# Gathering table rows channel-major in halves of the TensorE array, with similarities spread by small matmuls

### What does this kernel compute?

```python
# layer 0: clustering, per image, head (8) and quadrant (4) of 64 x 64 pixels
y = Wp @ gn(x) + bp                      # 512 channels: 32 point + 32 value per head
center = mean of y over 8 x 8 blocks     # 64 centres
sim = sigmoid(alpha * cos(x_point, c_point) + beta)
mv, idx = sim.max(centres), sim.argmax(centres)
agg = cat_c.at[idx].add(mv[:, None] * cat_x)      # values, and a column of ones
agg = agg[:, :-1] / agg[:, -1:]
disp = mv[:, None] * agg[idx]            # the gathered row of each pixel, times its similarity
x = x + Wm @ disp + bm
# layer 1: a gate per channel from the trace of a DCT of gn(x)
x = x + gn(x) * sigmoid(w2 @ relu(w1 @ y))
```

### What was edited?

The gather swaps the operands of its matmuls: the table is the stationary side (128 rows by 64 columns, one half of the array), the one-hot pixels stream through 256 at a time, and the result lands channel-major, 64 channels for each half. There are 12 such matmuls a group. The four transposes go. The similarity can then no longer be multiplied per pixel partition; its three bf16 parts, which the value path already makes, are packed for two groups in one 128 x 128 tile, turned by a DMA transpose, and spread to channels by eight matmuls with a constant selector of ones (128 rows by 64 columns, 128 pixels streamed). ScalarE copies the spread to SBUF, VectorE multiplies it by the gathered bank, and ScalarE makes the high part from SBUF in the next iteration. Gather, aggregation and spread stand next to each other in TensorE's program. The old group is now 20 iterations old instead of 21, one buffer of the value parts goes, and several instructions change their place in the programs of the engines.

```diff
-GATHER = 21
-MIX = 22
-ADD = 23
+GATHER = 20
+MIX = 21
+ADD = 22
...
-SIGS = 20
+SIGS = 2
+PAIRS = 8
...
-        gath = sb("gath", [P, TILES * HEADS * CH])
+        mvp = sb("mvp", [P, 2, P], BF16)
+        mvt = sb("mvt", [P, PAIRS, P], BF16)
+        sel = sb("sel", [P, 2, TILES, HEADS, CH], BF16)
...
+        mvx = sb("mvx", [P, M * PX])
...
-        second = [vals[:, 0].rearrange("p t h c -> p (t h c)")[:, 0:TILES * HEADS * CH], ysq, xh[:, 0], xl[:, 0], bank[1]]
-        sets = [(gath, dsq, dh, dl, bank[6]), second]
+        second = [vals[:, 0].rearrange("p t h c -> p (t h c)")[:, 0:M * PX], ysq, xh[:, 0], xl[:, 0], bank[1], bank[2]]
+        sets = [(mvx[:, :], dsq, dh, dl, bank[6], bank[3]), second]
...
+            def transpose_mv(q):
+                sp.wait_ge(s_mp, upto(2 * q + 1))
+                sp.wait_ge(s_ex, upto(2 * (q - PAIRS) + 1))
+                sp.wait_ge(s_mt[q % 2], upto(q // 2 - 1, 16))
+                sp.dma_start_transpose(mvt[:, q % PAIRS, :], mvp[:, q % 2]).then_inc(s_mt[q % 2], 16)
...
+                if on(i - 4) and i % 2:
+                    transpose_mv((i - 4) // 2)
...
+            for e in range(2):
+                rows = sel[:, e].rearrange("p t h c -> p (t h) c")
+                for part in range(PARTS):
+                    pool.affine_select(out=rows, in_=rows, compare_op=ALU.not_equal, fill=1.0,
+                                       base=-64 * e - 16 * part, pattern=[[-1, TILES * HEADS], [0, CH]],
+                                       channel_multiplier=1)
+                    pool.drain()
...
+                G0, G2, G3, JD = i, i - 2, i - 3, i - GATHER - 1
+                if on(JD):
+                    pool.wait_ge(s_dh, upto(JD))
+                    pool.wait_ge(s_o, upto(before(JD)))
...
+                    _, d_all, d_high, d_low, _, _ = weighted_set(JD)
+                    pool.tensor_tensor(d_low[:, :, :], d_all[:, :, :], d_high[:, :, :].bitcast(F32),
+                                       ALU.subtract).then_inc(s_dl, 1)
                 if on(G3):
                     pool.wait_ge(s_r1, upto(G3))
-                    pool.wait_ge(s_agg, upto(G3 - 1))
-                    pool.tensor_tensor(vals[:, REST2], vals[:, rest1(G3)], vtop[:, rest1(G3)],
+                    pool.tensor_tensor(vals[:, REST2], vals[:, REST1], vtop[:, REST1],
                                        ALU.subtract).then_inc(s_v3, 1)
+                R = (i - 20) // GROUPS
+                if (i - 20) % GROUPS == 0 and 0 <= R < 4 * N:
+                    table_rest(R)
...
-                R = (i - 20) // GROUPS
-                if (i - 20) % GROUPS == 0 and 0 <= R < 4 * N:
-                    table_rest(R)
...
-                    pool.wait_ge(s_agg, upto(G2 - 2))
-                    pool.tensor_tensor(vals[:, rest1(G2)], vals[:, whole(G2)], vtop[:, whole(G2)],
+                    pool.wait_ge(s_agg, upto(G2 - 1))
+                    pool.wait_ge(s_mp, upto(G2 - 1))
+                    pool.tensor_tensor(vals[:, REST1], vals[:, whole(G2)], vtop[:, whole(G2)],
                                        ALU.subtract).then_inc(s_r1, 1)
...
+                JD, JX, J3 = i - GATHER - 1, i - GATHER, lagged(i, ADD)
+                if on(JD):
+                    act.wait_ge(s_d, upto(JD))
+                    act.wait_ge(s_o, upto(before(JD)))
+                    act.wait_ge(s_dl, upto(before(JD)))
...
+                    _, d_all, d_high, _, _, _ = weighted_set(JD)
+                    nc.scalar.activation(d_high[:, :, :], d_all[:, :, :], ACT.Copy).then_inc(s_dh, 1)
+                if on(JX):
+                    act.wait_ge(s_ex, upto(JX))
+                    act.wait_ge(s_d, upto(before(JX)))
...
+                    spread, _, _, _, _, x_bank = weighted_set(JX)
+                    nc.scalar.activation(spread, x_bank[:, :], ACT.Copy).then_inc(s_mx, 1)
+                for n, c in units_at(i - 1):
...
+                if on(G3):
+                    q, e = G3 // 2, G3 % 2
+                    act.wait_ge(s_v3, upto(G3))
+                    act.wait_ge(s_mt[q % 2], upto(q // 2 - 1, 16))
+                    nc.scalar.activation(
+                        mvp[:, q % 2, 64 * e:64 * e + PARTS * TILES * HEADS].rearrange(
+                            "p (q a) -> p q a", q=PARTS),
+                        vtop[:, parts(G3), :, :, CH].rearrange("p q t h -> p q (t h)"), ACT.Copy).then_inc(s_mp, 1)
                 for n, link in fold_at(i):
...
-                if on(J1):
-                    dve.wait_ge(s_g, upto(J1))
-                    dve.wait_ge(s_dt, upto(J1 - 1))
-                    if J1 == late + 1:
-                        dve.wait_ge(s_v3, upto(NG - 1))
-                    g_out, g_bank = weighted_set(J1)[0], weighted_set(J1)[4]
-                    V.tensor_tensor(g_out.rearrange("p (a c) -> p a c", c=CH) if J1 >= late and J1 % 2 else
-                                    gath[:, :].rearrange("p (a c) -> p a c", c=CH),
-                                    g_bank[:, :].rearrange("p (a c) -> p a c", c=CH),
-                                    mv[:, J1 % SIGS].rearrange("p t (h o) -> p (t h) o", o=1).broadcast_to(
-                                        [P, TILES * HEADS, CH]), ALU.mult).then_inc(s_d, 1)
                 if on(G2):
...
+                if on(J2):
+                    dve.wait_ge(s_o, upto(J2))
+                    V.tensor_tensor(xr[:, J2 % SLOTS], xr[:, J2 % SLOTS], o_ps, ALU.add).then_inc(s_res, 1)
+                if on(J1):
+                    dve.wait_ge(s_g, upto(J1))
+                    dve.wait_ge(s_mx, upto(J1))
+                    dve.wait_ge(s_dl, upto(before(J1)))
...
+                    spread, d_all, _, _, g_bank, _ = weighted_set(J1)
+                    V.tensor_tensor(d_all[:, :, :].rearrange("p m f -> p (m f)"), g_bank[:, :], spread,
+                                    ALU.mult).then_inc(s_d, 1)
                 if on(G1):
...
-                if on(J1):
-                    pe.wait_ge(s_te[J1 % 4], upto(J1 // 4, 16 * TILES))
-                    pe.wait_ge(s_dh, upto(before(J1)))
-                    if J1 == late + 1:
-                        pe.wait_ge(s_hot[0], upto(NG - 1))
-                    weighted, g_bank = weighted_set(J1)[0], weighted_set(J1)[4]
-                    if J1 % GROUPS == 0:
-                        pe.wait_ge(s_tab, upto(J1 // GROUPS))
-                    for t in range(TILES):
-                        for kt in range(KT):
-                            c = t * 256 + kt * 64
-                            for part in range(3):
-                                op = mm(g_bank[:, c:c + 64], hot_t[:, J1 % HOTS, kt, t * P:(t + 1) * P],
-                                        tab[:, J1 // GROUPS % 2, part, kt].rearrange("p j c -> p (j c)"),
-                                        start=part == 0, stop=part == 2)
-                    op.then_inc(s_g, 1)
                 if on(G2):
                     b = G2 % 2
...
                     b = G2 % 2
                     pe.wait_ge(s_vs, upto(G2 - 1))
+                    pe.wait_ge(s_mx, upto(JX - 1))
...
                 if on(J1):
-                    pe.wait_ge(s_d, upto(J1))
+                    pe.wait_ge(s_te[J1 % 4], upto(J1 // 4, 16 * TILES))
+                    pe.wait_ge(s_d, upto(before(J1)))
...
+                    g_bank = weighted_set(J1)[4]
+                    if J1 % GROUPS == 0:
+                        pe.wait_ge(s_tab, upto(J1 // GROUPS))
                     for m in range(M):
-                        for t in range(TILES):
-                            c = t * 256 + m * P
-                            op = nc.tensor.transpose(g_bank[:, m * PX + t * P:m * PX + (t + 1) * P],
-                                                     weighted[:, c:c + P], ident[:, :])
-                    op.then_inc(s_dt, 1)
+                        for part in range(PARTS):
+                            for j in range(2):
+                                kt = 2 * m + j
+                                op = mm(g_bank[64 * j:64 * j + 64, m * PX:(m + 1) * PX],
+                                        tab[:, J1 // GROUPS % 2, part, kt].rearrange("p j c -> p (j c)"),
+                                        hot_t[:, J1 % HOTS, kt], start=part == 0, stop=part == PARTS - 1)
+                    op.then_inc(s_g, 1)
...
-                                        vtop[:, 2 * (G3 % 2):2 * (G3 % 2) + PARTS, t, h, :],
+                                        vtop[:, parts(G3), t, h, :],
                                         start=False, stop=False, skip_group_check=True)
...
                     op.then_inc(s_agg, 1)
+                if on(JX):
+                    q, e = JX // 2, JX % 2
+                    pe.wait_ge(s_mt[q % 2], upto(q // 2, 16))
+                    pe.wait_ge(s_vs, upto(min(G2, NG - 1)))
+                    pe.wait_ge(s_mx, upto(before(JX)))
...
+                    x_bank = weighted_set(JX)[5]
+                    for m in range(M):
```

(155 more changed lines are left out.)

### What did one profiled run look like?

One profiled execution on the slowest core, in us unless ns is written; L12 is line 12 of the kernel. 1 busy time (PEld: TensorE's weight loads), 2 busy tenths in 40 slices (PEclk: granted clock), 3 DMA queues, 4 the chain that ended last, 5 costly groups with the idle time before them and its releaser, 6 DMA issues.

```text
span 4731.9 us, 140607 instructions
## 1 busy us (share of the span) xinstructions
PE 4446.1 (94%) x51792; PEld 4274.1 (90%) x51792; DVE 3600.0 (76%) x7894; ACT 2761.4 (58%) x7819; POOL 3080.0 (65%) x3517
## 2 busy tenths in 40 slices
PE   2888999999999999999999999999999999999992
PEld 2788999999999999999999999999999999999982
DVE  5766688887888878887788878888788877777763
ACT  5555566665666656665666656666566655555542
POOL 2454565666766677767667667667676766776662
PEclk8999999999999999999999999999999999999996
DMA  5544455576877767877777767788677775666668
GB/s 181 125 102 110 110 123 127 131 190 163 191 188 189 190 170 190 189 188 179 178 189 188 187 166 188 190 189 192 160 190 191 189 172 145 156 151 156 154 154 262
DMA packets 1824970, 802.44 MB, mean 170 GB/s; under 512 B 1629328, under 2 KB 1629728, under 8 KB 1824288
## 3 DMA queue, kind: packets, MB, share of 16 engines
q1 hardware_dynamic: 1824288, 793.44, 68.5%
HBM read 398.82 MB, written 260.05 MB: 139 GB/s over the span
## 4 chain that ended last, share of the span: by engine, by line
PE 80%; POOL 6%; issue 5%; POOLq 2%; DMA 2%; ACT 2%; DVE 2%; SPq 1%; ACTq 0%; DVEq 0%
PE bank L1150 54%; PE bank L1317 9%; PE bank L1258 7%; PE bank L1303 4%; PE bank L1289 4%; POOL xl L741 2%; POOL fin L701 1%; POOL vals L694 1%; POOL vals L750 1%; DMA chunk<-x 1%; DVE hot L1060 1%; DMA out<-fin 1%; DMA xr<-x 1%; POOL dl L758 0%; POOLq L596 0%
## 5 line engine op out<-in xcount | busy, mean ns | idle before, releaser
L741 POOL TENSOR_TENSOR xl<-xr,xh 128x512 fp32r<-128x512 f32 x512 | 654.7, 1279 | 1124.9 <-ACT xh L892 1110.4
L867 ACT ACTIVATE yh<-bank,bpf 128x256 fp32r<-128x256 f32 x1024 | 430.1, 471 | 1068.4 <-PE bank L1150 1068.4
L1050 DVE TENSOR_TENSOR gath<-bank,mv 128x512 f32<-128x512 f32 x503 | 347.8, 691 | 620.7 <-PE bank L1258 620.6
L1035 DVE TENSOR_REDUCE rank<-bank 128x8 f32<-128x512 f32 x1024 | 697.5, 689 | 99.4 <-PE bank L1150 77.2
L758 POOL TENSOR_TENSOR dl<-dsq,dh 128x512 fp32r<-128x512 f32 x503 | 656.0, 1304 | 78.6 <-ACT dsq L931 78.4
L1150 PE MATMUL bank<-xh,wph 128*128 128x256 f32 x2048 | 582.3, 284 | 78.3 <-POOL xl L741 46.0
L1060 DVE TENSOR_TENSOR hot<-bank,rank 128x512 bf16<-128x512 f32 x1024 | 654.4, 680 | 0.0
L1150 PE MATMUL bank<-ch,yh 128*128 128x256 f32 x2048 | 625.0, 305 | 0.0
L1150 PE MATMUL bank<-wph,xh 128*128 128x256 f32 x2048 | 612.3, 299 | 0.0
L908 ACT ACTIVATE dh<-bank 128x512 fp32r<-128x512 f32 x503 | 300.4, 597 | 476.2 <-PE bank L1289 475.8
L1150 PE MATMUL bank<-dh,wmh 128*128 128x256 f32 x2012 | 568.2, 282 | 10.2 <-POOL dl L758 10.2
(11 more groups left out here) (200 smaller groups left out, 12661.0 us busy)
## 6 DMA issues: line engine op xcount, KB each, us to landing
xr<-x SPq DMA_DIRECT2D x1024, 128.0 KB, 2.5
mixed<-xr SPq DMA_DIRECT2D x480, 256.0 KB, 2.6
chunk<-x SPq DMA_DIRECT2D x448, 256.0 KB, 4.0
fin<-mixed SPq DMA_DIRECT2D x448, 256.0 KB, 3.7
out<-fin SPq DMA_DIRECT2D x896, 128.0 KB, 3.4
xr<-x SPq DMA_DIRECT2D x64, 256.0 KB, 6.6
hot_t<-hot SPq DMA_TRANSPOSE x1024, 2.5
out<-hot_t SPq DMA_DIRECT2D x18, 512.0 KB, 6.0
```

The source lines that it names most:

```text
L741: pool.tensor_tensor(xl[:, G0 % 2], xr[:, G0 % SLOTS], xh[:, G0 % 2].bitcast(F32), ALU.subtract).then_inc(s_xl, 1)
L867: op = nc.scalar.activation(yh[:, m], y_ps[:, m], ACT.Identity, bias=b[:, m:m + 1])
L1035: op = V.tensor_reduce(rank[:, t], sims[t], axis=AX.X, op=ALU.max)
L1050: V.tensor_tensor(g_out.rearrange("p (a c) -> p a c", c=CH) if J1 >= late and J1 % 2 else gath[:, :].rearrange("p (a c) -> p a c", c=CH), ...
```

### How fast was the old version?

| what | value |
|---|---|
| time, median of 3 runs | 4737.06 us (4732.34 to 4737.7) |
| the profiled execution: its own time, its span | 4733.63 us, 4731.9 us |
| PE busy (matmul) | 4446.1 us, 94% |
| PEld busy (weight load) | 4274.1 us, 90% |
| DVE, POOL, ACT busy | 3600.0, 3080.0, 2761.4 us (76%, 65%, 58%) |
| mean granted TensorE clock | 0.98 of full speed |
| chain that ended last | PE 80%, POOL 6%, issue 5%, others 2% or less each |

### Faster or slower?

The kernel now needs 2.5% less time.

The changed kernel takes 4618.81 us (median of 4 runs, 4615.02 to 4624.73) against 4736.35 us (median of 4 runs, the three above among them): ratio 0.9754, 95% interval 0.9737 to 0.9771, 117.5 us less. The forecast was 4650 us, in a range of 4580 to 4745.

A forecast was written before the change was run, and what follows sets the result against it. The prediction took TensorE to bound the loop. From 4737 us, -102 for the groups' saving, +26 for table waits and -9 for the drain gave 4652; it predicted 4650 us, range 4580 to 4745.

The forecast's parts named there:

- That TensorE bounds the loop and its columns count: Steady loop: TensorE is busy 594.5 of 600 us, VectorE 481, so columns streamed per group of pixels set the time.
- That the halves overlap: Gather and spread on TensorE: two array halves give nearly twice 2.2 columns per ns, 3072 columns in 0.70 us, 1024 in 0.25.
- The strongest way to slower: Gather and spread overlap at most at 3.0 columns per ns, take 1.37 us, total 4867 us; chance of slower 0.14.
- The saving per group: TensorE, each group: 0.95 us put in against 1.15 taken out, net -0.20 us, times 512 is -102 us.
- The price at a quadrant's end: First gather of a quadrant waits for the table's rest from GpSimd: 0.8 us in each of 32 quadrants, +26 us.
- That VectorE's and ScalarE's slack would hold the shorter iteration: Across the loop, VectorE and ScalarE gain little work and their slack should hold the shorter iteration; no time added.
- One iteration less in the drain: At the end of the loop, the drain has one iteration less, giving about -9 us.

### Why was the prediction right, and where some of its terms were not?

The main cause is TensorE's shorter stream: the four float32 transposes of each group are gone, and with the two halves of the array streaming side by side, the swapped gather and the new spread, with what they spare around them, cost hardly more than the old gather. A regular iteration went from 8.42 to 8.05 us. With four transposes put back alone it took 8.49 us and the kernel 4812.4 us, 194 more than with the change and 80 more than before it. So the transposes are worth 0.44 us, and all the rest of the change together costs 0.07 us a regular iteration.

*That TensorE bounds the loop and its columns count*: right. The transposes put back added their stream almost in full to the regular iteration.

*That the halves overlap, read from the aggregation's 3.0 columns per ns against the old gather's 2.2*: right, and it is what the gain rests on. With all 12 gather matmuls of a group put on one half, the kernel took 4905.5 us and an iteration 8.72 us, and the streams started 0.11 us apart, the last 1.23 us after the first; on two halves pairs start together, and the last starts 0.57 us after the first. The Trainium skill, "TensorEngine Tiling (Array Packing)", section "Tiling Modes", says that tiles of the array load weights and multiply in parallel; the trace agrees, with 0.57 us for two halves and about 1.23 for one.

*The strongest way to slower, halves overlapping no more than the aggregation shows, 4867 us*: did not come. The aggregation's 3.0 columns per ns took in the step to the norms behind it: in the kernel before, its 16 weight loads started within 0.33 us, so 99 columns went every 0.022 us, 4.5 per ns, and another 0.19 us passed before the first load of the norms.

*The saving per group, 0.20 us, 102 in all*: mis-sized. It was 0.37 us, 189 in all. The gather took 0.57 us and not 0.70. The aggregation took 0.47 us with the spread behind it, where it had taken 0.52 with the norms behind it. The spread took 0.37 us and not 0.25; 0.20 of that passed between its last weight load and the first of the norms. The rest, 0.11 us, had stood ahead of the old gather and was not in the sum: its first load started 0.22 us after the one before it (2302.68 and 2302.90), and the products that now follow each other there start theirs 0.12 us apart.

*The price at a quadrant's end, 0.8 us of wait for the table, 26 in all*: mis-sized, and the main route was missed. About 74 us were given back, and that is a net figure: TensorE's wait for the low part of x, 46 us in 32 waits before, fell to 16 in 11. VectorE waited 97.9 us for the quadrant's denominators instead of 29.8, in large part because the change also moved ScalarE's copy of the totals behind the square of y. Behind that wait stood what the spread and the norms need, and TensorE paused for 0.9 and 0.4 us. With that copy alone put ahead of the eviction and the square of y, VectorE waited 53.4 us, the kernel took 4567.7 us, 51 less, and the loop gave back 25 us. The wait for the table itself is real and larger than forecast: in that run it stood at 51 us in 31 waits, where the changed kernel showed 21.

After most of these pauses the granted clock stood at half for some 3 us, 1.2 in place of 2.4 GHz. One such stretch cost little in the end, as it took the place of the table's wait: quadrants at the same place in an image took 132.9 us with one, 133.1 without one, where the gather waited 1.5 us for the table, and 131.5 with the copy put back.

*That VectorE's and ScalarE's slack would hold the shorter iteration*: right for regular iterations, wrong for the one that closes a quadrant. Busy shares (79% for VectorE) say nothing of a single wait placed ahead of other work.

*One iteration less in the drain, 9 us*: did not come. From the last norms to the end it took 166.1 us before (4731.9 - 4565.8) and 165.5 after; the chain that ended last runs there through the stores of the second layer's output, in both kernels.

The misses pulled against each other, +87 us in the saving, -48 at the quadrants' ends and -9 in the drain, so the forecast of 4650 lay 31 us above the measured 4619. That they nearly cancelled was luck: without the late copy the time is 4567.7 us, below the range of 4580 to 4745.

### What carries over to other kernels?

Where TensorE is the limit, count columns and look for matmuls that fill only half of the array: put side by side on both halves, their streams overlap, and replacing a transpose by an operand swap was then nearly free here (0.07 us an iteration). When a change reorders several engines' programs, look through the rare iterations too (here one in 16), and ask of each wait what stands behind it on its engine; a copy that stood two instructions later, and made VectorE wait 1.4 us longer in each quadrant, cost 51 us. After a fix, read the trace again: a second wait can be hidden behind the first.

### What did the runs show of the hardware?

The order in which the gather's matmuls on the two halves stood in the program made no difference clear of noise: three on one half and then three on the other took 4621.9 us (one run), against 4615.0 to 4624.7 alternating, and started in the same pairs. With all of a group's gather on one half, matmuls of the next step started up to 0.21 us ahead of older ones (2255.09 against 2255.30), so TensorE did not start them in its program's order. The Trainium skill, "TensorE: Matmul & The Clock Gate", section "Part 3: Packing small matmuls — row/col tiling", says that matmuls start and end in the program's order, a "strict FIFO, no reordering"; for the starts of these matmuls the trace does not agree, and the measurement decides.

The granted clock fell to half after pauses of 0.90 and 0.42 us that lay close together, and matmuls of 256 columns then started 0.21 to 0.22 us apart instead of 0.11. Such pauses did not decide it alone. In 24 quadrants of the kernel after (545 to 3665 us) TensorE paused for 0.89 to 1.41 us ahead of the spread and then for 0.41 to 0.42 ahead of the norms. The clock fell soon after in 20 of them, and the next gather then waited at most 0.3 us for its table; in the other four it stayed full, and the gather waited about 1.5. A single pause of 1.45 us, in the run with the copy put back, was not followed by a fall: the 20 us around it show 1.00. What tells these cases apart was not tried.
